# Attention on one core: the first weighted values of each half step as one undivided block at the end of their step, and the output projections moved to other steps

## The diff under test

In `weighted_values` the block of step `kt == 0` of each half step is no longer issued in two parts of 256 queries, the first of them in the middle of the step. The first call returns at once, and the second, at the end of the step, issues all 512 queries and counts for two in `av_done`. The wait for `o_copied` moves with it. Because of the lag of two steps this block stands in step 2, behind the transpose. The blocks of the other seven steps stay in halves. `PROJECT` places the eight tiles of a batch's output projection in steps 4 and 7 of the first four half steps, instead of in steps 5, 8, 11, ..., 26 of the batch (5, 0, 3, 6, 1, 4, 7 and 2 of their half steps).

```diff
--- before.py
+++ after.py
@@ -730,7 +730,7 @@
 
 
     TURN_KT = 2
-    PROJECT = {5 + 3 * n: (n // QT, n % QT) for n in range(KT)}
+    PROJECT = {KT * (n // 2) + (4, 7)[n % 2]: (n // QT, n % QT) for n in range(KT)}
 
     def has_maxima(b, hs):
 
@@ -902,16 +902,18 @@
             def weighted_values(b, s, part):
 
                 kt, g = s % KT, s // KT // HALVES
-                queries = slice(part * BANK // 2, (part + 1) * BANK // 2)
-                if part == 0:
+                if kt == 0 and part == 0:
+                    return
+                queries = slice(0 if kt == 0 else part * BANK // 2, (part + 1) * BANK // 2)
+                if kt == 0 or part == 0:
                     pe.wait_ge(s_read, S_USE[b, s, PER_GROUP - 1] + 1 + read0)
-                if kt == 0 and part == 0:
+                if kt == 0:
                     pe.wait_ge(o_copied, HALF_STEPS * b + s // KT + copied0)
                 for j in range(PER_GROUP):
                     ins = pe.matmul(psum[32 * j:32 * j + 32, O_BANK, queries], maxima.v_ones[:, g, kt],
                                     probs[:, kt % NR, HEAD_AT[j], queries],
-                                    start=(kt == 0 and part == 0), stop=(kt == KT - 1), skip_group_check=True)
-                ins.then_inc(av_done, 1)
+                                    start=(kt == 0), stop=(kt == KT - 1), skip_group_check=True)
+                ins.then_inc(av_done, 2 if kt == 0 else 1)
 
             def turn_max(b, s):
```

## The computation

```python
xn = _layernorm(x)
q = (xn @ Wq).reshape(B, T, 16, 16)
k = jnp.repeat((xn @ Wk).reshape(B, T, 4, 16), 4, axis=2)
v = jnp.repeat((xn @ Wv).reshape(B, T, 4, 16), 4, axis=2)
scores = jnp.einsum('bqhd,bkhd->bhqk', q, k) * 16 ** (-0.5)
weights = jax.nn.softmax(scores, axis=-1)
s = jnp.einsum('bhqk,bkhd->bqhd', weights, v).reshape(B, T, 256) @ Wo
g = _silu(ffn(xn))          # silu(gate) * up, then down, weights * 1/127
out = x + s * g
```

## Where the time went without the edit

| | |
|---|---|
| median of 3 runs | 3309.15 us (3308.21 to 3312.71) |
| profiled execution | 3308.9 us, span 3307.1 us |
| PE (TensorE matmul) busy | 3187.4 us, 96% |
| DVE (VectorE) busy | 2777.6 us, 84% |
| ACT (ScalarE) busy | 2591.3 us, 78% |
| POOL (GpSimd) busy | 697.7 us, 21% |
| granted TensorE clock | 0.99 |

### One profiled run, no edit

The page is one execution under the profiler, slowest core; times in us unless marked ns, Lnnn a source line. Parts: engine busy times, 40 slices in busy tenths (PEclk is TensorE's granted clock), DMA queues, the critical chain, the costliest instruction groups (busy, mean ns, idle before and its releaser), DMA issues.

```text
span 3307.1 us, 74850 instructions
## 1 busy us (share of the span) xinstructions
PE 3187.4 (96%) x29379; PEld 1101.2 (33%) x29379; DVE 2777.6 (84%) x2999; ACT 2591.3 (78%) x5025; POOL 697.7 (21%) x903
## 2 busy tenths in 40 slices
PE   7999999997999999999999999999999999999997
PEld 3555555551222222222222222222222222222222
DVE  5555555559999999999999999999999999999992
ACT  2443444335989898989899999999998989898986
POOL 3544454440020202020101111110102020202012
PEclk9999999997999999999999999999999999999999
DMA  3223222331232222323242322222233222232311
GB/s 95 86 82 89 76 82 86 88 93 30 72 73 82 67 85 60 95 54 96 53 106 58 99 78 68 78 70 79 70 87 67 86 62 85 60 95 53 103 56 65
DMA packets 323493, 253.64 MB, mean 77 GB/s; under 512 B 126848, under 2 KB 283776, under 8 KB 323200
## 3 DMA queue, kind: packets, MB, share of 16 engines
q1 hardware_dynamic: 323200, 249.56, 27.7%
HBM read 155.06 MB, written 93.32 MB: 75 GB/s over the span
## 4 chain that ended last, share of the span: by engine, by line
PE 59%; ACT 15%; issue 2%; DMA 0%; POOL 0%; ACTq 0%; DVE 0%; POOLq 0%; SPq 0%
PE psum L911 29%; PE psum L898 16%; ACT probs L1005 13%; PE psum L123 10%; PE psum L930 4%; ACT o_sum L980 2%; PE psum L921 1%; DMA inv_wide<-inverses 0%; ACTq L1004 0%; DMA inverses<-inv_b 0%; POOL y_b L1070 0%; DMA wo<-w_o 0%; DVE minus_max L152 0%; POOL o_norm_t L1063 0%; POOL y_b L1072 0%
## 5 line engine op out<-in xcount | busy, mean ns | idle before, releaser
L152 DVE TENSOR_REDUCE minus_max<-psum 128x1 f32<-128x1024 f32 x2048 | 2351.6, 1216 | 143.7 <-PE psum L123 116.1
L1005 ACT ACTIVATE probs<-psum 128x512 f32<-128x512 f32 x4096 | 2194.0, 597 | 193.4 <-PE psum L898 121.9
L911 PE MATMUL psum<-probs,v_ones 128*32 128x256 f32 x16384 | 1309.2, 391 | 50.3 <-ACT o_sum L980 50.3
L898 PE MATMUL psum<-q_stack,k_stack 50*128 50x512 f16 x4096 | 1249.7, 383 | 4.9 <-DMA wo<-w_o 4.8
L123 PE MATMUL psum<-k_stack,q_stack 48*128 48x512 f16 x4096 | 1224.4, 385 | 15.7 <-DVE minus_max L152 14.5
L911 PEld LDWEIGHTS psum<-probs,v_ones 128*32 128x32 f32 x16384 | 326.5, 108 | 849.1 <-issue 428.2
L898 PEld LDWEIGHTS psum<-q_stack,k_stack 50*128 50x128 f16 x4096 | 251.8, 93 | 866.9 <-ACT probs L1005 739.4
L1054 POOL CAST max_parts<-max_turned 16x128 f16<-16x128 f32 x127 | 35.5, 280 | 1645.1 <-ACT max_turned L989 1645.1
L442 DVE SCALAR_TENSOR_TENSOR h_t<-psum,silu_gate 128x512 f32<-128x512 f32 x192 | 132.8, 692 | 224.0 <-ACT silu_gate L673 224.0
L564 PE MATMUL psum<-xn_high,w_half 128*128 128x512 f16 x768 | 292.3, 381 | 8.8 <-issue 8.8
L564 PE MATMUL psum<-xn_low,w_half 128*128 128x512 f16 x768 | 292.1, 380 | 0.0
(11 more groups left out here) (76 smaller groups left out, 1469.7 us busy)
## 6 DMA issues: line engine op xcount, KB each, us to landing
q_stack<-q_parts SPq DMA_DIRECT2D x768, 64.0 KB, 2.6
outputs<-o_sum SPq DMA_DIRECT2D x128, 256.0 KB, 2.0
x_t<-x SPq DMA_DIRECT2D x32, 512.0 KB, 4.4
q_parts<-parts SPq DMA_DIRECT2D x64, 256.0 KB, 2.1
gate_rows<-gate_t SPq DMA_DIRECT2D x32, 512.0 KB, 3.2
x_b<-x SPq DMA_DIRECT2D x16, 1024.0 KB, 7.7
gate_b<-gate_rows SPq DMA_DIRECT2D x16, 1024.0 KB, 10.4
o_b<-outputs SPq DMA_DIRECT2D x64, 256.0 KB
```

The source lines that it names most:

```text
L152: self.nc.vector.tensor_reduce(self.minus_max[:, half, unit:unit + 1], self.psum[:, bank:bank + 2].rearrange("p a n -> p (a n)"), AX.X, AL ...
L898: pe.matmul(psum[:, use % S_BANKS], maxima.k_stack[rows, g, kt * P:(kt + 1) * P], maxima.q_stack[rows, g, half, HEAD_AT[j]], start=True, s ...
L911: ins = pe.matmul(psum[32 * j:32 * j + 32, O_BANK, queries], maxima.v_ones[:, g, kt], probs[:, kt % NR, HEAD_AT[j], queries], start=(kt == ...
L1005: nc.scalar.activation(probs[:, kt % NR, j], psum[:, use % S_BANKS], ACT.Exp, scale=SCORE_SCALE).then_inc(s_read, 1)
```

## Expected

TensorE's queue was taken to set the pace between boundaries, ScalarE at the boundary. Later scores were put at +43 us and projections at 0; the sum was written 3309 + 45 = 3354 us, range 3322 to 3378 us.

## Timing with the edit

Run time went up by 0.68%.

| | before | after |
|---|---|---|
| median | 3310.07 us (3308.21 to 3312.71) | 3332.71 us (3331.83 to 3333.59) |
| ratio to before | | 1.0068, 95% interval 1.0055 to 1.0081: 0.7% slower, clear of the noise, though less than 2% |
| span of the profiled execution | 3307.1 us | 3331.6 us |

A forecast was written before the change was run, and what follows sets the result against it.

The forecast's parts named there:

- The bound: Between two boundaries TensorE's queue sets the pace; at the boundary ScalarE does, with TensorE waiting 0.42 us for its copy.
- The vanished wait: At the boundary, TensorE's 50.3 us wait for the output bank's copy disappears as a named wait but doesn't become work.
- The length of the block: Behind the transpose, the whole block takes about 0.99 us, 1.14 at most, where half a block takes 0.57 us.
- The mis-sized term: In step 2 the transpose waits for ScalarE's exponentials and comes at about 1524.54 instead of 1524.62: 0.08 us won.
- The projections: Moved from steps 0, 1 and 2 to steps where TensorE is full too: counted 0, with 10 us either way.
- The other side: If scores 3 and the transpose don't wait for banks, TensorE fills its 0.42 us: 3289 us; chance of faster 0.13.

## Review

### Why the prediction was right, and which of its terms was mis-sized

The prediction was slower, 3354 us, range 3322 to 3378. Measured were 3332.71 us against 3310.07, ratio 1.0068 (1.0055 to 1.0081). Direction, mechanism and range held; of the 45 us forecast, 22.6 came, about half.

**The main cause.** The first weighted values of a half step moved behind the transpose in TensorE's queue, which runs in order. In that step TensorE has gaps: ScalarE has spent 0.46 us on the copy of the output bank, and scores 3 and the transpose wait for PSUM banks that it must free. The block could have run in these gaps; behind the transpose it runs after them, 1.00 us long, and the next scores wait behind it. ScalarE's idle time ahead of the first exponential of step 3 went from 0.16 to 0.69 us. Part of that it had lost sooner before the change, waiting for scores 2; from its copy to that exponential it took 3.11 us before (1522.77 to 1525.88) and 3.32 after (1549.97 to 1553.29). A half step went from 18.46 to 18.65 us: 0.19 x 127 = 24 us. That order is the cause, and not only argued: with nothing but the block and the transpose exchanged in the queue, the kernel took 3313.48 us instead of 3332.71, and the half step 18.48 us instead of 18.65. That the block was undivided plays next to no part: in two halves at the same late place it took 3333.96 us and 18.66 us.

**The bound.** The prediction had TensorE's queue set the pace between boundaries, and that held: outside the boundary a pair of scores with its maxima scores and half a block took 1.11 us before and after. A half step less the stretch from scores 0 of step 2 to the first values of step 3 is 18.46 - 3.48 = 14.98 us before and 18.65 - 3.67 = 14.98 after, so the whole difference arose at the boundary.

**The vanished wait.** The prediction had the 50.3 us wait for the copy disappear as a named wait but not as time, and that held. That wait shows 0.0 us after, and it came back under other names: of the maxima scores for VectorE (14.5 us in the page before, 39.9 after; the prediction did not have this one, and it ended before the banks came free) and of scores 3 and the transpose for banks that ScalarE frees. TensorE's work in the stretch from scores 0 of step 2 to the first values of step 3 can be summed: three score groups of 0.54, two half blocks of 0.57 and 0.20 for the transpose make 2.96 us before; three of 0.54, one block of 1.00 and 0.20 make 2.82 after. The stretch took 3.48 and 3.67 us. So TensorE's idle time there grew from 0.52 to 0.85 us, although its largest named wait had gone and its work had shrunk by 0.14 us. PE's busy time as the profile counts it rose in the same stretch, from 3.06 to 3.31 us, since records of neighbouring matmuls overlap (scores have records of 0.39 us and can start 0.23 us apart), and there were fewer close neighbours.

**The length of the block.** Forecast 0.99 us from the records of 512-column and 256-column matmuls; measured 1.00.

**The mis-sized term: when the transpose comes.** The forecast won 0.08 us there; it was 0.21. The transpose came 2.14 us behind scores 0 before and 1.93 after. The prediction put it 1.15 us, two exponentials, behind the end of the copy, at 1524.54. The length was nearly right: the exponentials of scores 0 and 1 took 1.12 us in both traces. The starting point was wrong: 1524.54 - 1.15 = 1523.39, about where the copy's record ends (1523.36), while the first exponential starts at 1523.24, 0.47 us behind the copy's start and inside its record of 0.59 us. The trace before already had this. After the change the same pair ran from 1550.43 to 1551.55, and the transpose was issued 0.05 us later. Before the change the exponential of scores 1, whose bank the transpose needs, ended at 1524.36, and the transpose came at 1524.62 because TensorE was busy with scores 2 and 3 until then. So the next scores came 0.43 - 0.21 = 0.22 us later, of which the first scores of step 3 give back 0.03 (0.54 instead of 0.57 us to the next block): 0.19 in place of 0.34 us, or 24 us in place of 43. The prediction's sum also used 45 us where its terms make 43; the other 2 us have no source.

**The projections.** Counted as 0, within 10 us. With their move alone the kernel took 3307.31 us, ratio 0.9989 (0.9979 to 0.9999); the traces give 2.6 us less. The prediction had it that projections in steps 0, 1 and 2 lengthen the boundary. Only the one in step 2, the transpose's own, shows it (1.37 us against 1.06 in steps 4 or 7), and a half step with three of them had paid less for each (1.01). From the first copy of the output bank to the last, the traces show 2474.4 us before, 2471.7 with the projections moved, and 2496.4 with the block moved too: 2.6 us back and 24.6 on top (from unrounded times), together the 22.0 us by which the changed stage grew.

**The other side.** The case for 3289 us was that the block would hide behind ScalarE's backlog. The ring holds three entries. When the transpose was issued (1551.61), ScalarE had work until 1552.60, 0.99 us, and the next exponential could start only 0.20 + 1.00 + 0.48 = 1.68 us after that issue. The difference is the 0.69 us of idle time. The reading that ScalarE itself was near its limit (idle about 0.16 us in a half step) was wrong. The four exponentials of 2.35 us in the trace before were held up by TensorE: scores 2 were issued 1.60 us behind scores 0 (1524.08), and their exponential began at 1524.50, 0.14 us after the one before had ended. With scores 2 issued after 0.45 us, the same four took 2.10 us, 0.48 us from start to start. Between boundaries TensorE feeds one each 0.55 us (28 in 15.47 us). At 0.48 us each, 32 exponentials take 15.4 us of a half step of 18.46; ScalarE has slack over a half step, but not over the boundary. By the Trainium skill, ScalarE: Activation LUTs, section What ACT_TABLE_LOAD costs, an ACTIVATE with immediate scale and bias takes 186 ns plus 0.833 ns an element and overlaps its neighbour by some 93 ns, which as an estimate is 0.52 us for 512 elements; the traces show 0.48, so the measurement decides, but either is below the 0.55 that TensorE's pace made of it.

**A second theory that fell.** I expected the whole block in the old, early place to save 0.14 us a half step, since TensorE's work shrinks by that. It took 3362.15 us, 18.89 us a half step, 0.43 more. There the longer block holds scores 2 back, ScalarE idles 0.57 us, and TensorE then waits 0.26 us for the bank of those same scores. Ahead of scores that a starved engine waits for, the 0.42 us that the block was longer cost 0.43 us.

What stays open: with the block ahead of the transpose TensorE still idles 3.49 - 2.82 = 0.67 us at each boundary, more than before, for a half step of nearly the same length. The kernel with the block in its two old parts and only the projections moved, 3307.31 us, was faster than every kernel with the whole block. A place between scores 2 and scores 3 wasn't tried.

### What to carry to other kernels

A named wait at the head of a queue is only the place where a gap shows. Before moving work to get rid of it, list what else the engine can issue in the gap: if that is three scores and then waits for banks, the moved work is exactly what the gap was good for. In an in-order queue, look first at putting work that is ready ahead of work that must wait for a buffer (19 us here), and not right ahead of what the other engine is starved for (0.43 us a half step here). Count from the next instruction's start and not from the end of the record before it, since records overlap. Take an engine's own pace from two neighbouring starts with nothing to wait for, and not from a run that another engine feeds.

### What the runs showed of the hardware that was not expected

- An exponential of 128x512 from PSUM has a record of 0.60 us (0.63 for the first ones behind the copy), but the next one can start 0.48 us after it: four and the read behind them took 1.92 us (1550.43 to 1552.35). Fed by TensorE they start 0.55 us apart, and the records still touch, so that ScalarE looks full when it isn't.
- Eight f32 matmuls of 256 columns in a row took as long as four of 512 (1.00 us). Interleaved with other matmuls each half, four of 256 columns, took 0.57 us. So a second half in a row adds 0.43 us, and 0.14 us go with each separate piece, not with the number of instructions.
